# Last heads' denominators and last gates spread by TensorE products, `down` of batch 6 in quarters, first four scan broadcasts issued together

**Profile.** One profiled execution on the slowest core, in us unless ns is written; L12 is line 12 of the kernel. 1 busy time (PEld: TensorE's weight loads), 2 busy tenths in 40 slices (PEclk: granted clock), 3 DMA queues, 4 the chain that ended last, 5 costly groups with the idle time before them and its releaser, 6 DMA issues.

```text
span 1376.2 us, 21975 instructions
## 1 busy us (share of the span) xinstructions
PE 1209.3 (88%) x7697; PEld 725.6 (53%) x7697; DVE 987.6 (72%) x1636; ACT 654.1 (48%) x1306; POOL 285.3 (21%) x363
## 2 busy tenths in 40 slices
PE   7589989898768989898889989998999999998987
PEld 6478878787334334434544543554454455454353
DVE  6858877888467777985897896798789677454223
ACT  3667768665315334355345534455534533533411
POOL 1084445440303103202110320230041201000000
PEclk9589999999877789999899997999999999999899
DMA  7498878885252243253135333325324401310101
GB/s 199 150 304 296 285 241 282 277 256 186 94 122 95 85 101 98 76 108 100 66 99 115 111 92 78 103 95 112 98 86 108 109 27 33 60 26 17 40 24 39
DMA packets 99528, 168.42 MB, mean 122 GB/s; under 512 B 25973, under 2 KB 53469, under 8 KB 99357
## 3 DMA queue, kind: packets, MB, share of 16 engines
q1 hardware_dynamic: 76636, 90.98, 24.6%
q0 software_dynamic: 22784, 76.04, 17.6%
HBM read 142.68 MB, written 11.17 MB: 112 GB/s over the span
## 4 chain that ended last, share of the span: by engine, by line
PE 40%; DVE 16%; DMA 7%; issue 6%; ACT 4%; SPq 1%; POOL 1%; DVEq 0%; POOLq 0%; ACTq 0%
PE bank L1202 9%; PE bank L1220 4%; PE bank L1239 4%; PE bank L1409 3%; PE bank L1305 3%; PE bank L1269 3%; PE bank L1273 3%; DMA rec_wide<-head_recips 2%; DVE neg_max L1579 2%; PE bank L1205 2%; PE bank L1242 2%; DMA q_all<-q_kind 2%; ACT probs L1424 2%; DVE sc_state L298 1%; PE bank L1399 1%
## 5 line engine op out<-in xcount | busy, mean ns | idle before, releaser
L1579 DVE TENSOR_REDUCE neg_max<-bank 128x2 f32<-128x1024 f32 (+3 forms) x256 | 203.8, 817 | 158.2 <-PE bank L1242 149.0
L1424 ACT ACTIVATE probs<-bank 128x1024 f32<-128x1024 f32 (+1 forms) x192 | 169.1, 881 | 305.2 <-PE bank L1205 287.7
L1202 PE MATMUL bank<-q_all,kk 49*128 49x512 f32 (+3 forms) x1024 | 219.3, 506 | 23.5 <-ACT probs L1424 17.9
L212 POOL DMA_DIRECT2D sc_bc_wide<-scan_bc x128 | 73.4, 573 | 503.9 <-DVE sc_ub L291 257.8
L764 PE MATMUL bank<-xcol,wst 128*128 128x128 f32 x1152 | 144.0, 279 | 5.3 <-DMA wst<-bias_cols 5.3
L298 DVE TENSOR_TENSOR_SCAN sc_state<-sc_a,sc_ub 128x1024 f32<-128x1024 f32 x64 | 145.9, 2279 | 0.1
L764 PEld LDWEIGHTS bank<-xcol,wst 128*128 128x128 f32 x1152 | 137.1, 195 | 6.9 <-DMA wst<-bias_cols 6.9
L1239 PE MATMUL bank<-kr,q_all 48*128 48x512 f32 (+3 forms) x512 | 110.4, 428 | 33.5 <-DVE neg_max L1579 32.5
L1202 PEld LDWEIGHTS bank<-q_all,kk 49*128 49x128 f32 x1024 | 80.7, 193 | 104.3 <-issue 49.8
L883 POOL DMA_INDIRECT xrow<-sorted_in,token_of x72 | 93.1, 1293 | 152.3 <-PE bank L755 106.0
L906 DVE SCALAR_TENSOR_TENSOR hid<-bank,wst,gel 128x128 f32<-128x128 f32 x288 | 80.3, 340 | 42.7 <-issue 41.1
(11 more groups left out here) (276 smaller groups left out, 1868.9 us busy)
## 6 DMA issues: line engine op xcount, KB each, us to landing
sc_bc_wide<-scan_bc POOLq DMA_DIRECT2D x128, 512.0 KB
wst<-in_wexp SPq DMA_DIRECT2D x72, 512.0 KB
q_all<-q_kind SPq DMA_DIRECT2D x96, 128.0 KB, 4.5
rec_wide<-head_recips SPq DMA_DIRECT2D x32, 256.0 KB
p_t<-gates_turned SPq DMA_DIRECT2D x16, 512.0 KB
sorted_out<-xrow SPq DMA_DIRECT2D x8, 576.0 KB
rows_all<-in_x SPq DMA_DIRECT2D x8, 256.0 KB, 4.9
sorted_in<-rows_all SPq DMA_DIRECT2D x8, 256.0 KB, 5.7
```

The source lines that it names most:

```text
L1202: mm(bank[1][:, par, at:at + n], kk[rows, b % 2, kt * P:(kt + 1) * P], q_all[rows, quad // 2 % 3, pair, kt * P:L].bitcast(F32), start=True ...
L1424: af(probs[:, slot % RING, :, 0:width], bank[1][:, :, 0:width], ACT.Exp, scale=0.125).then_inc(s["p_ready"], 1)
L1579: last = v.tensor_reduce(neg_max[:, quad % 2, i, pr:4:2], bank[0][:, :, at:at + (i + 1) * P], AX, ALU.max, negate=True)
```

**Old kernel.**

| | us |
|---|---|
| median of 3 runs | 1371.29 (1367.74 to 1376.86) |
| the profiled execution | 1377.96 |
| its span, first to last instruction | 1376.2 |
| TensorE busy | 1209.3 (88%) |
| VectorE busy | 987.6 (72%) |
| ScalarE busy | 654.1 (48%) |
| mean granted TensorE clock | 0.926 of 2.4 GHz |

**Reference program.**

```python
x = L0_attn_x
xn = _layernorm(x)
x = x + _L0_attn_ref(xn, ...) * _silu(_L0_ffn_ref(xn, ...))     # scan, then experts
xn = _layernorm(x)
s = _L1_attn_ref(xn, ...)                                       # one causal head
g = _silu(_L1_ffn_ref(xn, ...))
return x + s * g

# _L1_ffn_ref: 16 latent heads, then a mixture of 8 small experts and a shared one
att = softmax(where(mask, q @ k.T / 8, -inf))                   # per head
x = x + concat(att @ v) @ Wo
h = _rmsnorm(x)
comb = top2(softmax(h @ Wgate + bias)), normalised              # the gates
y = sum_e comb[e] * ((silu(h @ Wg[e]) * (h @ Wu[e])) @ Wd[e]) + shared
return x + y
```

**Modification.** Five edits, all in `layer1`:

- The last quad's denominators no longer go through SyncE. TensorE turns them from rows to columns (`last_reciprocals`, four products of 4 columns into bank 6), VectorE inverts 128x16 values, TensorE spreads them (16 products with a broadcast column as weights and the identity as moving operand, bank 7), and VectorE multiplies `o` by bank 7.
- The last batch's gates are transposed right behind its gate products into a bank of the finished scores, copied, and spread by 8 products of 64 output rows behind up part 0 into the four banks 0 to 3. VectorE multiplies the four parts one by one from there.
- `down` of batch 6 moves from slot 190 to 191 and 192, in four quarters: one behind the last scores, one behind the last weighing, two between the products for the denominators. Its addition, tanh, result and store move three slots later (`late`).
- The filler ahead of the last `attention` goes, and that ahead of the last `down` shrinks to 4.
- The first four scan broadcasts of batch 3 stand together in slot -21.

```diff
+        def late(slot, what):
+
+            b = due(slot - 3, what)
+            return b if b == B - 2 else b if (b := due(slot, what)) != B - 2 else None
...
-                    if (quad := quad_due(slot, DENS)) is not None:
+                    if (quad := quad_due(slot, DENS)) is not None and quad < QUADS - 1:
                         denominators(quad)
...
-                    if (b := due(slot, "result")) is not None:
+                    if (b := late(slot, "result")) is not None:
                         store(b)
...
+                def down_part(b, j, to):
+                    for n in range(MT + 1):
+                        last = mm(to[:, j * P:(j + 1) * P], hm[:, n, j * P:(j + 1) * P], c["wd1"][:, n * P:(n + 1) * P],
+                                  start=(n == 0), stop=(n == MT))
+                    return last
+
+                def last_reciprocals():
+
+                    turned_dens = claim(6, s["den_ready"], 1)
+                    wide = claim(7, s["yn_ready"], QUADS)
+                    rows = o[:, (QUADS - 1) % HEADS_KEPT, :]
+                    pe.wait_ge(s["o_ready"], QUADS)
+                    for j in range(J):
+                        last = mm(turned_dens[:, 4 * j:4 * j + 4], rows[:, j * P:(j + 1) * P], ident[:, LAT:P:32], start=True, stop=True)
+                    last.then_inc(s["den_psum"], 1)
+                    down_part(B - 2, 2, bk(5))
+                    pe.wait_ge(s["den_ready"], 1)
+                    for j in range(J):
+                        for h in range(4):
+                            last = mm(wide[32 * h:32 * h + 32, j * P:(j + 1) * P], prob[:, j, h:h + 1].to_broadcast([P, 32]), ident[:],
+                                      start=True, stop=True)
+                    last.then_inc(s["rec_psum"], 1)
+                    down_part(B - 2, 3, bk(5)).then_inc(s["moe_psum"], 1)
...
+                    if slot == LAST_SLOT + 1:
+                        down_part(B - 2, 1, bk(5))
+                        last_reciprocals()
...
                         to = claim(5, s["x2_ready"], b + 1)
-                        if b == B - 1:
-                            keep_clock(to, 50)
...
                         gate_part(b, 4, 5)
+                        if b == B - 1:
+                            pe.wait_ge(s["gates_ready"], B)
+                            pe.wait_ge(s["p_ready"], SLOTS * B)
+                            for j in range(J):
+                                last = tr(bank[1][0:E, 1, j * P:(j + 1) * P], gates[:, j, :], ident[:])
+                            last.then_inc(s["gates_psum"], 1)
...
+                        if b == B - 1:
+                            pe.wait_ge(s["gates_t_ready"], B)
+                            pe.wait_ge(s["max_used"], 6 * QUADS)
+                            for n in range(MT):
+                                for half in range(2):
+                                    e = 32 + 2 * n + half
+                                    last = mm(bank[n // 2][64 * half:64 * half + 64, n % 2, :], ident[32:32 + E, e:e + 1].to_broadcast([E, 64]),
+                                              gates_t, start=True, stop=True)
+                            last.then_inc(s["wide_psum"], 1)
                         up_part(b, 1, 7)
...
-                    if (b := due(slot, "down")) is not None:
+                    if (b := due(slot, "down")) is not None and b != B - 2:
                         to = claim(5, s["moe_ready"], b + 1)
                         if b == B - 1:
-                            keep_clock(to, 50)
+                            keep_clock(to, 4)
...
+                    if slot == LAST_SLOT:
+                        to = claim(5, s["moe_ready"], B - 1)
+                        pe.wait_ge(s["hm_ready"], B - 1)
+                        down_part(B - 2, 0, to)
...
+                    if slot == SCAN_START - 7:
+                        for k in range(2):
+                            for what in range(2):
+                                scan.load_rows(pool, SCANNED, k, what)
...
+                    if slot == LAST_SLOT + 1:
+                        dve.wait_ge(s["den_psum"], 1)
+                        v.reciprocal(prob[:, :, 0:4], bk(6)[:, 0:4 * J].rearrange("p (j h) -> p j h", j=J)).then_inc(s["den_ready"], 1)
+                        dve.wait_ge(s["rec_psum"], 1)
+                        rows = o[:, (QUADS - 1) % HEADS_KEPT, :]
+                        v.tensor_tensor(rows, rows, bk(7), ALU.mult).then_inc(s["yn_ready"], 1)
...
+                    if slot == WHEN["gate_hidden"] + SLOTS * (B - 1):
+                        dve.wait_ge(s["wide_psum"], 1)
+                        dve.wait_ge(s["hm1_ready"], (MT + 1) * B)
+                        for n in range(MT):
+                            last = v.tensor_tensor(hm[:, n, :], bank[n // 2][:, n % 2, :], hm[:, n, :], ALU.mult)
+                        last.then_inc(s["hm_ready"], 1)
```

More of the change, by code:

```diff
@@ L981 @@
 LEAD = 8
+LAST_SLOT = SLOTS * B - 1
 RING = 3
@@ L1158, in _ @@
                         query_rows(b, 0, 1)
-                    if (b := due(slot, "turn_gates")) is not None:
+                    if (b := due(slot, "turn_gates")) is not None and b < B - 1:
                         spread_gates(b)
@@ L1505, in _ @@
                         silus(b, 3, 5, (7, 5))
-                    if (b := due(slot, "turn_gates")) is not None:
+                        if b == B - 1:
+                            act.wait_ge(s["gates_psum"], B)
+                            act.wait_ge(s["gates_out"], 16 * (B - 1))
+                            af(gates_t, bank[1][0:E, 1, :], ACT.Copy).then_inc(s["gates_t_ready"], 1)
+                    if (b := due(slot, "turn_gates")) is not None and b < B - 1:
                         act.wait_ge(s["gates_psum"], b + 1)
@@ L1532, in _ @@
                             af(p1_t[:, g, 0:width], bk(5 + g)[:, 0:width], ACT.Copy).then_inc(s["pt_ready"], 1)
-                    if (b := due(slot, "final")) is not None:
+                    if (b := late(slot, "final")) is not None:
                         act.wait_ge(s["moe_ready"], b + 1)
@@ L1625, in _ @@
                         v.reciprocal(recs[:], dens[:]).then_inc(s["recip_ready"], 1)
-                    if (quad := quad_due(slot, TAKE)) is not None:
+                    if (quad := quad_due(slot, TAKE)) is not None and quad < QUADS - 1:
                         dve.wait_ge(s["rec_in"], 16 * (quad + 1))
```

18 lines of the change are left out of this document (8 added, 10 removed).

**After the run.** Change in run time: -1.1%.

Five executions of the changed kernel have a median of 1358.66 us (1350.42 to 1361.54), five of the kernel before on the same chip 1373.45 us (1367.74 to 1376.86): 14.8 us less, a ratio of 0.989 with a 95% interval of 0.984 to 0.993. The prediction was 1357.4 us, 13.9 us less. The profiled execution took 1361.54 us, with a span of 1359.7 and a mean granted clock of 0.920. The total is the predicted one. The two terms that make it are not.

The account below looks back on a forecast made before the run. Tail waits for DMA round trips of the last denominators and gates were taken to bound the end. Heads 8.8 plus gates 5.1, broadcasts 0, save 13.9 us: 1371.3 to 1357.4 us, range 1353 to 1362.

Parts of the forecast that it names:

- the heads: Last quad's denominators by TensorE, batch 6's down in quarters: attention starts 8.8 us sooner, bounds 6.9 to 10.3.
- the gates: Last batch's gates by TensorE: last down starts 12.4 us after the last gate product, 5.1 us saved, bounds 1.9 and 5.6.
- The handover of bank 5: Before the last attention, VectorE must add down to x2: 0.70 us plus two semaphore hops, 0.8 us.
- The spreading of the reciprocals: 32 TensorE instructions in the heads part: 2.1 us by count, 1.1 by columns, 3.8 one after the other.
- The denominators: Four products (eight instructions) turning denominators from a row to columns: 1.0 us, bounds 0.5 and 1.2.
- the weight loads: Cited rule: loads overlap products only across row groups; its share gives two tiles 1.6x, gate products 4.5 us, 0.5 later.
- rival 1: Clock falls before the last down, TensorE idling around the shortened filler: 1.7 us more, 1359.1 us; chance 0.22.
- Rival 2: Gate products do not run side by side: 7.2 instead of 4.0 us, 1360.6 us; chance 0.12.
- Broadcasts: Four scan broadcasts issued together on GpSimd: 0 us gained, up to 1 us lost if other loads slow.
- rival 3: Head gains: moved broadcasts let q_all land in 4.5 us, not 6.87; 2.4 us go, 1355.0 us; chance 0.13.
- rival 4: Early shift changes the scan loop's rhythm and clock: 18 us slower, kernel ends at 1375; chance 0.05.
- The store of batch 6: Leaves at 1325, its tile rewritten at 1329.6: costs nothing while it lands within 4.6 us.

Follow-up runs that it names:

- e5: Changed kernel with batch 6's down in one piece ahead of the last slot's scores, no quarters between denominators and spreading; 1358.36 us, 0.991 of the kernel before.
- e4: Changed kernel with gate products contracting 128 rows in place of 8; 1357.82 us, 0.992 of the kernel before.
- e8: Changed kernel with gate products contracting 32 rows (32 to 63) in place of 8; 1357.57 us, 0.991 of the kernel before.
- e2: Only the gates part of the change, with 4 filler instructions before the last down, on the kernel before; 1365.11 us, 0.996 of the kernel before.
- e6: Changed kernel with gates spread by columns like the reciprocals, without transposes or copy; 1357.42 us, 0.991 of the kernel before.
- e3: Kernel before with only the scan's first four broadcasts issued together; 1370.28 us, 1.000 of the kernel before.
- e9: Changed kernel with its gate products of 8 rows issued twice over; 1364.71 us, 0.995 of the kernel before.
- e11: Changed kernel with gate products contracting 32 rows, issued twice over; 1363.96 us, 0.996 of the kernel before.
- e10: Changed kernel with gate products contracting 128 rows, issued twice over; 1355.23 us, 0.990 of the kernel before.

**Why the prediction was right, and where it was not.**

**The total.** 13.9 us forecast, 14.8 measured. That they agree so well is partly luck: the stages gave 12.1 us in the profiles, the heads 1.0 more than forecast and the gates 2.9 less, and the rest is scatter of the loop.

**The heads: right in mechanism, 1.0 us too small.** The handover of bank 5 is what ended last, as forecast: 0.02 + 0.70 + 0.04 us in the chain, against 0.8. Mis-sized were the two groups of products that the trace did not show. The spreading of the reciprocals was priced by the number of instructions at 2.1 us; it took 1.01. The price by moving columns, which stood beside it as the low bound (1.1 us), was the true one: four column groups side by side, 4096 columns. The denominators took 0.79 us against 1.0. The rest agreed: `down` in 1.37 + 1.31 + 1.22 + 1.33 = 5.2 us against 5.66, the scores 1.5 against 0.9, both from the place of the half clock. The reciprocal took 0.3 us and hid behind a quarter, the copy by ScalarE too; e5 shows what they cost bare, 2.0 us with the wide product.

On the weight loads the sum went by the trace's row and not by what the prediction cites from the Trainium skill ("TensorE: Matmul & The Clock Gate", the part on row and column tiling), and that held: 32 spreading instructions in 1.01 us would need some 3.8 one after another, and two column groups gave 3.65 us in place of twice that. The prediction's estimate from the Trainium skill's figure, 1.6x, would have been 4.5 us.

**The gates: the sum was right at full clock, the clock was not.** 12.4 us forecast, 12.15 in e4 and e8, 12.14 in e5. The step that failed is the one under rival 1: "12 us of solid work ahead of them". The work was solid in time, but its middle was products of 8 rows, and the clock fell in or right behind these in two profiles of three. I asked where TensorE would idle, put the fall before the last `down` and gave it 1.7 us; the fall came within the gate products or behind them and took 3.1 us in the changed kernel, 1.5 in e2 and nothing in e5. The last `down` ran at the full clock in all three. Rival 1 as it was written came about in one run, e6: 6.36 - 4.73 = 1.6 us under the last `down`, for the 1.7 forecast. Rival 2, products one after another, was wrong: they ran side by side at either clock (in e9 at 0.50 six instructions passed in 2 us, where one after another each would need 0.9).

**Broadcasts: right as far as can be told**, 0.5 us by e3's median with an interval of 4 to either side; `q_all` landed in 6.93 us, so rival 3's gain did not come about, and nothing like rival 4's 18 us did.

**The store of batch 6** and the shorter filler did what the steps said: L1738 started at 1324.24, released by GpSimd's root and not by the store, and the last 40 products took 4.75 us.

**What to carry to other kernels.**

A reduction or a spreading over partitions that goes by DMA to DRAM and back (1.89 + 1.35 + 4.85 us here) is cheaper as a few products with the identity, once TensorE idles on filler anyway; price such products by moving columns over the column groups that run side by side, not by their number. Let consecutive ones go to different column groups (3.71 against 4.54 us here). Give them all 128 rows, by padding or by taking the untransposed form: one pass took 3.65 us with 8, 32 or 128 rows at full clock, and with 8 or 32 the clock may fall in it or under what comes next. For one pass the medians do not show the difference; the stages do. And where profiles of one loop differ by 10 us, compare stages, not spans.

**What the runs showed of the hardware.**

- The granted clock fell to 0.50 with TensorE busy without a gap, 2 to 5 us after the start of products that contract 8 or 32 rows. One pass of 3.65 us lost it in two profiles of four (changed kernel and e2; not e5 and e8), a doubled one in two of two (e9, e11). With 128 rows, everything else equal, it stayed at 1.00 (e4, and e10 doubled).
- The same pauses did and did not cost the clock: behind 0.79 and 1.55 us the last `down` took 6.36 us in e6 and 4.73 in the changed kernel and seven other runs (e2, e4, e5, e8 to e11).
- A product with 4 moving columns is not free: the eight instructions of the denominators, each with 128x128 weights, took 0.79 us, 0.1 us each, where the same loads with 128 moving columns take 0.12 to 0.13 (L1284, 1.22 us for ten).
